# A value product between two halves of the output products, and two copies and products reordered on ScalarE and GpSimd

### What does this kernel compute?

```python
# x: 4 x 512 tokens of 512; 16 heads of 128, latent keys of 128, rotary part of 64
def xattn(q, kv, seg_id, ...):
    kv_c, q_c = kv @ W_kvc, q @ W_dq
    q_nope, q_rope = heads(q_c @ W_uq), rope(heads(q_c @ W_qr))
    k_nope, v, k_rope = heads(kv_c @ W_uk), heads(kv_c @ W_uv), rope(kv_c @ W_kr)
    scores = (q_nope @ k_nope + q_rope @ k_rope) * scale
    good = (k_ids <= seg_id) & (k_ids >= seg_id - 8)
    attn = softmax(where(good, scores, -1e30))
    return (attn @ v) @ W_o
def ffn(x):            # bit_linear: 8-bit rows of x, ternary weights
    return bit_linear(silu(bit_linear(x, gate)) * bit_linear(x, val), outw)
x = x + xattn(layernorm(x), ctx_2048, itok, ...)
x = x + ffn(layernorm(x))
```

### What does the change do?

TensorE's output products of a unit, twelve matmuls, are split in two halves of six, with the value product of the unit before between them. ScalarE copies the value product (`ol_high`) and then the probabilities (`p_high`), both ahead of the sum or the rounding of a weight piece; before, that piece came first, then the probabilities, then the value product. GpSimd makes the product with the reciprocal ahead of the upper rotary half (`rope_high`), which stood before it.

```diff
-                def out_proj(U, i, u, ended=None):
-                    pe.wait_ge(S["ol_ready"], U + 1)
-                    if u == 0:
-                        wait(pe, S["out_added"], i)
-                    for j in range(HU):
+                def out_proj(U, i, u, ended=None, heads=range(HU)):
+                    if heads.start == 0:
+                        pe.wait_ge(S["ol_ready"], U + 1)
+                        if u == 0:
+                            wait(pe, S["out_added"], i)
+                    for j in heads:
...
-                    mm.then_inc(ended or S["op_done"], 1)
+                    if heads.stop == HU:
+                        mm.then_inc(ended or S["op_done"], 1)
...
+                        half = HU // 2 if W == 1 else HU
                         if not (first and u <= 1):
-                            out_proj(U - 2, i if u > 1 else i - 1, (u - 2) % NU)
+                            out_proj(U - 2, i if u > 1 else i - 1, (u - 2) % NU, heads=range(0, half))
                         if not (first and u == 0):
                             mix(U - 1, i if u else i - 1)
+                        if not (first and u <= 1) and half < HU:
+                            out_proj(U - 2, i if u > 1 else i - 1, (u - 2) % NU, heads=range(half, HU))
...
+                        if not (first and u == 0):
+                            ol_high(U - 1, (u - 1) % 2)
+                        p_high(U, u % 2)
+                        if u == 0:
+                            keys_out(i)
                         if u % W == 0 and g < NM and terns:
                             round_w(i, g)
...
-                        p_high(U, u % 2)
-                        if u == 0:
-                            keys_out(i)
-                        if not (first and u == 0):
-                            ol_high(U - 1, (u - 1) % 2)
...
                         nc.gpsimd.tensor_tensor(tA[:, :, :], tA[:, :, :], tB[:, :, :], ALU.add).then_inc(S["rope_sum"], 1)
+                        return
...
+                def rope_high(i, g):
+                    G = i * NG + g
+                    if W == 1:
                         pool.wait_ge(S["rope_sum"], G + 1)
...
                         nc.gpsimd.tensor_tensor(p3, p3, rc[u % 2][:, :].unsqueeze(2).to_broadcast([P, HU, KW]),
                                                 ALU.mult).then_inc(S["p_ready"], 1)
+                        if W == 1 and g < NG - 1:
+                            rope_high(i, g + 1)
+                        elif W == 1 and not last:
+                            rope_high(i + 1, 0)
```

More of the change, by code:

```diff
@@ L1070, in rope_add @@
                         nc.gpsimd.tensor_tensor(tA[:, :, :], tA[:, :, :], tB[:, :, :], ALU.add).then_inc(S["rope_sum"], 1)
+                        return
+                    wait(pool, S["sc_done"], (G - 1) * W)
+                    nc.gpsimd.tensor_tensor(qrt[g % 2][:, :, :], tA[:, :, :], tB[:, :, :], ALU.add).then_inc(S["qr_ready"], 1)
+                def rope_high(i, g):
+                    G = i * NG + g
+                    if W == 1:
                         pool.wait_ge(S["rope_sum"], G + 1)
@@ L1074, in rope_add @@
                                                 ALU.mult).then_inc(S["rope_hi"], 1)
-                        return
-                    wait(pool, S["sc_done"], (G - 1) * W)
-                    nc.gpsimd.tensor_tensor(qrt[g % 2][:, :, :], tA[:, :, :], tB[:, :, :], ALU.add).then_inc(S["qr_ready"], 1)
                 def stage_keys(i):
@@ L1128, in phase1 @@
                 rope_add(0, 0)
+                rope_high(0, 0)
                 tile(0)
```

### What did one profiled run look like?

One profiled execution on the slowest core, in us unless ns is written; L12 is line 12 of the kernel. 1 busy time (PEld: TensorE's weight loads), 2 busy tenths in 40 slices (PEclk: granted clock), 3 DMA queues, 4 the chain that ended last, 5 costly groups with the idle time before them and its releaser, 6 DMA issues.

```text
span 729.2 us, 17583 instructions
## 1 busy us (share of the span) xinstructions
PE 682.4 (94%) x5834; PEld 417.8 (57%) x5834; DVE 579.0 (79%) x1355; ACT 498.0 (68%) x1151; POOL 348.0 (48%) x568
## 2 busy tenths in 40 slices
PE   6998599999999999999999999999889999999994
PEld 3455366667667667666676676766534444444442
DVE  5778788788897897887887887888678878888863
ACT  4668567566666666777787787787756766767671
POOL 2047356556556555546466465464413343342421
PEclk9958999999999999999999999999999999999998
DMA  8968144533433434325415415515122323232231
GB/s 302 327 216 281 19 120 53 130 94 79 122 86 95 115 76 111 115 47 129 131 36 137 130 36 137 130 36 130 30 45 58 72 59 86 57 72 58 72 73 47
DMA packets 121334, 75.65 MB, mean 104 GB/s; under 512 B 103504, under 2 KB 106960, under 8 KB 121296
## 3 DMA queue, kind: packets, MB, share of 16 engines
q1 hardware_dynamic: 117968, 64.71, 34.8%
q0 software_dynamic: 3328, 10.49, 4.5%
HBM read 46.03 MB, written 4.19 MB: 69 GB/s over the span
## 4 chain that ended last, share of the span: by engine, by line
PE 28%; issue 20%; POOL 19%; ACT 13%; DVE 11%; DMA 4%; SPq 3%; POOLq 1%; ACTq 0%; DVEq 0%
PE bank L671 15%; PE bank L683 7%; POOL tA L1070 5%; POOL pr_all L1101 5%; POOL qrt L1073 4%; DMA tern<-in_wo 3%; ACT pr_all L893 3%; ACT win L861 2%; POOL cs_sb L1044 2%; DVE mx L1539 2%; DVE tB L1481 2%; DVE win L1488 2%; PE bank L666 2%; PE bank L592 1%; DVE x_all L1638 1%
## 5 line engine op out<-in xcount | busy, mean ns | idle before, releaser
L592 PE MATMUL bank<-vo,win 128*128 128x512 f16 x768 | 176.2, 379 | 0.2 <-DVE win L1488 0.2
L893 ACT ACTIVATE pr_all<-bank,nm,factors 128x96 f32<-128x96 f32 x256 | 106.9, 427 | 91.2 <-DVE nm L1542 91.2
L592 PEld LDWEIGHTS bank<-vo,win 128*128 128x128 f16 x768 | 73.1, 98 | 76.6 <-DVE win L1488 0.5
L671 PE MATMUL bank<-tern,xnT 128*128 128x512 bf16 x512 | 116.1, 380 | 0.0
L1070 POOL TENSOR_TENSOR tA<-tA,tB 128x256 f32<-128x256 f32 x64 | 49.7, 777 | 131.5 <-DVE tB L1481 131.5
L1488 DVE TENSOR_TENSOR win<-bank,win 128x512 f16<-128x512 f32 x64 | 44.3, 691 | 56.5 <-ACT win L861 56.5
L671 PEld LDWEIGHTS bank<-tern,xnT 128*128 128x128 bf16 x512 | 47.5, 98 | 60.1 <-issue 7.2
L1105 POOL TENSOR_TENSOR psplit<-pr_all,psplit 128x384 f16<-128x384 f32 x64 | 58.5, 914 | 47.3 <-ACT psplit L867 47.3
L540 PE MATMUL bank<-qcs,projw 128*128 128x128 f16 x768 | 75.0, 219 | 0.0
L1673 DVE SCALAR_TENSOR_TENSOR vo<-bank,small,vo 128x512 f32<-128x512 f32 x64 | 46.5, 748 | 26.6 <-ACT vo L955 15.3
L683 PE MATMUL bank<-tern,vo 128*128 128x512 bf16 x256 | 60.1, 379 | 0.8 <-ACT vo L990 0.8
(11 more groups left out here) (248 smaller groups left out, 1597.5 us busy)
## 6 DMA issues: line engine op xcount, KB each, us to landing
stage<-in_gate SPq DMA_DIRECT2D x16, 512.0 KB, 4.0
stage<-in_val SPq DMA_DIRECT2D x16, 512.0 KB, 4.7
stage<-in_outw SPq DMA_DIRECT2D x16, 512.0 KB, 5.5
tern<-in_wo SPq DMA_DIRECT2D x1, 4096.0 KB, 22.2
vo<-in_ctxT SPq DMA_DIRECT2D x3, 1024.0 KB, 9.7
stage<-in_uqT SPq DMA_DIRECT2D x1, 1536.0 KB, 15.8
vo<-in_ctxT SPq DMA_DIRECT2D x4, 256.0 KB, 5.3
pt_sb<-psplit SPq DMA_TRANSPOSE x64, 3.1
```

Source lines behind the costliest of these rows:

```text
L592: mm = nc.tensor.matmul(ps_out[:, :], ol[u % 2][:, q, j, :], vo[:, h, w, :], start=(h + w + q == 0), stop=(h == H - 1 and w == 1))
L671: mm = nc.tensor.matmul(ps[half][:, :], xqT[:, k, :], w[:, k, c * 512:(c + 1) * 512], start=False, stop=(k == KD - 1))
L893: ins = nc.scalar.activation(pr[u % 2][:, j * KW:(j + 1) * KW], ps_s[u % 2][:, j * KW:(j + 1) * KW], ACT.Exp, scale=sexp, bias=nm[u % 2][: ...
```

### What were the times without the change?

| what | value |
|---|---|
| profiled execution | 730.98 us, span 729.2 us |
| PE busy | 682.4 us (94%) |
| DVE busy | 579.0 us (79%) |
| ACT busy | 498.0 us (68%) |
| POOL busy | 348.0 us (48%) |

### What did the forecast say?

The loop from scores through reciprocal and rotary halves to the next scores was taken as the bound; 0.9 + 0.5 - 0.6 gives 0.8 us per tile, some 12 over 15 tiles, 8 taken: 740 us, range 724 to 754.

### Faster or slower?

Run time went up by 0.57%.

The changed kernel took 736.16 us (median of eight runs, 733.69 to 737.29) against 731.8 us for the kernel before: a ratio of 1.0057, with a 95% interval of 1.0044 to 1.0069. The profiled execution took 737.29 us, its span is 735.4 us.

A forecast was written before the change was run, and what follows sets the result against it.

The forecast's parts named there:

- what the delay is: In each unit's loop, next scores need VectorE's lower rotary half, which needs GpSimd's upper half, now behind the reciprocal's product.
- the gain: Most of VectorE's 46.3 us waiting for ScalarE's copy returns as other waits; some 0.3 us kept in each first two units.
- My sum: Per tile 0.9 + 0.5 - 0.6 is 0.8 us slower, some 12 us over 15 tiles, of which 8 were taken.
- 0.9 us in the third unit: Upper half put behind GpSimd's product, so the lower half ends near 436.5 and the scores begin about 0.9 us later.
- 0.5 in the fourth: Fourth unit: both GpSimd operations were queued together at 440.38, so the lower rotary half slips by about 0.5 us.
- 0.6 us gained elsewhere: First two units of a tile: some 0.3 us each kept from VectorE's former wait for ScalarE's copy.
- the delay of 0.9 + 0.5: Per tile, later scores in the third unit (0.9 us) and a later lower half in the fourth (0.5 us).
- The rival: VectorE's order, not the loop, sets the unit; a third of 46.3 us gained, near 717 us; faster by over 0.5%: 0.27.

### Why the prediction came out right in direction, and which step of it failed

**The outcome and its main cause.** I had forecast 740 us (724 to 754), slower; the kernel took 736.16 us against 731.8 us, a ratio of 1.0057 (1.0044 to 1.0069). The main cause is GpSimd's new order, the product with the reciprocal ahead of the upper rotary half. Made alone in the kernel before, it made that kernel 6.0 us slower (737.64 us, ratio 1.0075). With the old order put back alone in the changed kernel, that one was 7.7 us faster (728.51 us), so that TensorE's and ScalarE's new orders together are a gain of 3.2 us (ratio 0.9957). The two add to 6.0 - 3.2, or 2.8 of the 4.4 us measured; the other 1.6 us lie within what the intervals of the three ratios leave open.

**Right: what the delay is.** I had said that the next scores hang on VectorE's lower half, that half on GpSimd's upper half, and that a tile's third and fourth units would feel the new order, the first being covered by VectorE's statistics. The profile shows VectorE waiting for the upper half 42 times in 14 tiles, 34.2 us in all, where no such wait was listed before; a tile's first unit has none. The second unit, which the sum counted on the side of the gain alone, has it too.

**Wrong: the size of the delay per tile, and with it the sum.** My sum said 0.9 us in the third unit, 0.5 in the fourth, 0.6 us gained elsewhere, hence 0.8 us per tile and 12 us, of which I took 8. The middle of the loop grew by 0.87 us in 13 tiles, 0.07 us per tile. The failed step is the delay of 0.9 + 0.5, or 1.4 us per tile: GpSimd's new order alone made a tile 0.35 us longer. The table has the mean time from a unit's scores to the next scores in these 13 tiles (us), for the kernel before, the changed kernel, the kernel before with GpSimd's new order alone, and the changed kernel with GpSimd's old order.

```
              before   after   GpSimd's new order alone   GpSimd's old order put back
first unit      6.47    6.52                       6.47                          6.51
second unit     6.65    6.82                       6.94                          6.67
third unit      7.94    7.67                       7.88                          7.70
fourth unit     6.84    6.96                       6.96                          6.71
tile           27.90   27.96                      28.25                         27.59
```

With GpSimd's new order alone the second unit got about 0.3 us longer and the fourth 0.12 us, and the third, which I had charged with 0.9 us, got 0.06 us shorter.

Part of the error is that the sum kept the lower half's old duration of 0.63 us. That duration already held a delay: the lower half used to run beside GpSimd's product and ended 0.28 to 0.29 us after it, whether it had started 0.48 us into the product (434.87, 0.63 us long) or 0.09 us into it (441.04, 1.02 us long). Behind the product it takes 0.43 us. So the way from the reciprocal to its end grew from 1.36 to 2.10 us in the third unit and from 1.84 to 2.11 us in the fourth, 0.74 and 0.27 us. The other part is time that comes back ahead of the third unit's reciprocal. The maximum started at 430.08 before and at 434.14 after, and the reciprocal followed 4.06 us later before and 3.71 us after: two key products of VectorE that had taken 0.90 us beside GpSimd's upper half took 0.53 us without it. And part of the new wait only replaces an old one: with GpSimd's new order alone, VectorE's wait for ScalarE's copy fell from 47.3 to 24.8 us. In the second unit of the same tile the way from its scores to the next is 6.72 us instead of 6.52 us.

The Trainium skill, page SBUF — State Buffer, section Who interferes with whom, says that a VectorE instruction with two SBUF inputs contends with a GpSimd instruction that reads SBUF. The traces agree: the lower half, with both inputs in SBUF, averages 715 ns before, beside the product in three units of four, and 424 ns after, behind it. The Trainium skill, on the same page in section SBUF: two separate sides, adds that whichever starts first holds the shared pair of ports for its whole instruction. The lower half's end, 0.28 to 0.29 us behind the product's however early it had started, agrees with that; but these 0.28 us are less than the 0.43 us that it takes alone, so not all of its work was held back until the product's end.

**Half right: the gain.** I had expected most of VectorE's 46.3 us for ScalarE's copy to come back as other waits and 0.6 us per tile to be kept. With GpSimd's old order the two other parts keep 0.30 us per tile (358.68 us instead of 362.64 us in 13 tiles), and VectorE's wait for the scores grows from 1.8 to 34.0 us. What ScalarE's order and TensorE's split each give was not measured apart. With GpSimd's new order beside them the same tiles take 4.83 us more than that, which is more than was gained. The loss of 0.35 us and the gain of 0.30 us, each measured alone, leave 0.05 us per tile, near the 0.07 us of the whole change.

**Not in the prediction: the two ends.** In the loop gain and loss nearly cancel; what is left in the profile lies at its ends, which the forecast did not name: 2.86 us in the first tile and 1.49 us behind the last unit, of 6.2 us. So that the whole change came out slower, as forecast, is in part luck: the sum that gave the direction comes to nearly nothing in the loop for which it was made. Splitting the output products leaves only six of them ahead of the value product. In the last unit, which projects no queries, the value product then waits 1.48 us for its transposed probabilities with six products still to come, and the feed-forward part begins 2.07 us after the last reciprocal instead of 0.58 us. With that unit unsplit it is 0.72 us. The first tile, in the profiled executions, grew from 26.75 to 29.61 us. There the lower half meets GpSimd's subtraction instead and takes 1.15 us; with the old order in that unit alone, the next scores come 0.74 us earlier (6.34 us behind the first instead of 7.08 us). Another part of the first tile is TensorE's clock, which the last section tells of, and it isn't an effect of the change that I could show. The two kernels that mend one end each took 734.77 and 735.0 us, both below 736.16 us, but their intervals overlap that of the changed kernel.

**The rival.** The strongest way to be faster that I had named, VectorE's order as the bound with a third of its 46.3 us of waits for ScalarE's copy gained, would have given 717 us. Even without GpSimd's part the gain was 3.2 us.

### What carries over to other kernels?

Before an operation is moved on GpSimd, look at which VectorE instructions run beside it: a duration read from the trace can already contain a wait for the other engine, and it shrinks when the neighbour moves (here from 715 to 424 ns on average). A wait that vanishes on one engine is a gain only as far as the loop's longest way is shorter; here, with the two gainful parts alone, VectorE's 46.3 us of waits for a copy went and the kernel was 3.2 us faster. And an order that suits the middle of a loop should be checked at its first and last turn, where the work that covers a wait is missing.

### What was not expected of the hardware?

The lower half's end stood 0.27 to 0.29 us behind the end of the GpSimd operation that had started first, in every such unit of the kernels before and after: it was 0.53 to 1.03 us long beside the product, 1.15 us beside the subtraction in the first tile, and 0.42 to 0.43 us alone. GpSimd pays as well: in the stretch from 112 to 505 us its subtraction averaged 914 ns before and 1006 ns after. It took 1.10 to 1.11 us where the lower half had started 0.09 to 0.10 us ahead of it, and 0.91 to 0.93 us elsewhere in these tiles.

TensorE's granted clock fell to its lower level, 1.2 of 2.4 GHz, for some us in the first tile in five of the six traces and not in that of the kernel before. The scores of the second unit, first product to maximum, then took 2.43 us with GpSimd's old order put back in the changed kernel and 1.36 us in the kernel before, though TensorE had stood idle for 3.23 and 3.22 us ahead of them. Near the end of the attention, in tile 16, it fell in four of the six traces, the kernel before among them, and not in the other two. The changed kernel, with the fall, took 50.59 us for tile 15 and three units of tile 16; the kernel that differs from it in its very first unit alone took 49.45 us without the fall. What decides it in one execution stays open. The Trainium skill, page TensorE: Matmul & The Clock Gate, section What's actually happening, says that this clock has two levels and that TensorE's recent activity sets which one is granted; the rows show both levels behind equal gaps.
